# Experts' gates spread by transfers through outside memory, batch 1's strips made on TensorE, and a new order of the steps

### Which function is being tuned?

```python
# layer 0: 15 routed experts of width 128, 3 chosen per token, and one shared expert
probs = softmax(xt @ router_W + router_b)
top_p, top_i = top_k(probs, 3)
cw = zeros((n, 15)); cw[token, top_i] = top_p            # the gates
h = relu(einsum('nd,edh->neh', xt, eW1) + eb1)
ye = einsum('neh,ehd->ned', h, eW2) + eb2
y = einsum('ned,ne->nd', ye, cw) + relu(xt @ sW1 + sb1) @ sW2 + sb2

# layer 1: 64 routed experts of width 32, 8 chosen, gates normalised; two shared of width 256
h = silu(xf @ W1[e] + B1[e]) @ W2[e] + B2[e]
y = sum over e of cw[:, e] * h  +  the two shared experts
```

### Which lines change?

The gates, once transposed, are kept whole in float32 and written to outside memory by SyncE (`gw`); eight transfers per stage (`gb`) read them back, each spread over 128 partitions for two pieces, into a new pool of four buffers. The selection matmuls, the gates' low part (`cslo`) and the split of the second bias are gone; the product with the second bias (`mf`) runs in float32, and the first products no longer wait for it. Layer 1's experts are put in another order, so that one transfer serves two pieces. Batch 1 makes its strips as batch 0 does (`DIRECT = 2`). Priorities and pool sizes are new. Cut to its core:

```diff
-         ... "pair": 4, "norm": 16, "front": 1, "hold": 2, "turn": 1, "A": 5, "B": 5}
+         ... "pair": 5, "gate": 4, "norm": 16, "front": 1, "hold": 2, "turn": 1, "A": 4, "B": 4}
-OFFSETS = [0, 8239, 24478, 40717, 56957, 75196, 88435, 94675]
+OFFSETS = [0, 15569, 32138, 54707, 78276, 101845, 126414, 142983]
-BIAS = {"r3": -2000, "vc": 5000, "rstd": -1000, "half": -12000, ...
+BIAS = {"w0": 8000, "nm": 8000, "r1": 4000, "stack1": 1000, "tx": 3000, "weights": -8000, "ea": -3000, "dh": -3000,
+        "r2": -8000, "ed": 8000, "kv": -8000, "rows": 3000, "pk": -1000}
-STICK = 2000
+STICK = 1000
-DIRECT = 1
+DIRECT = 2
...
-        add("ACT", "cshi", (m,), 270, [("ct", (m,))])
-        add("DVE", "cslo", (m,), 448, [("cshi", (m,))], give=[("bank", ("ct", m))])
+        add("ACT", "cshi", (m,), 270, [("ct", (m,))], give=[("bank", ("ct", m))])
+        add("SP", "gw", (m,), 600, [("cshi", (m,))], late=2200)
+        for g in range((NROUTED[m] + 1) // 2):
+            add("SP", "gb", (m, g), 600, [("gw", (m,))], take=[("gate", (m, g))], late=3000)
-        add("PE", "mf", (m,), 460, [("cslo", (m,))], take=[("bank", ("moe", m))])
+        add("PE", "mf", (m,), 435, [("cshi", (m,))], take=[("bank", ("moe", m))])
-            add("PE", "eu", (m, e), 432 + 117 * routed, [("pair", (m, e // 2)), ("mf", (m,)), ("tc", (n,))],
+            add("PE", "eu", (m, e), 432, [("pair", (m, e // 2)), ("tc", (n,))],
-                add("DVE", "eg", (m, e), 335, [("ea", (m, e))], give=[("bank", ("eu", m, e))])
-            add("PE", "ed", (m, e), 446, [("eg" if routed else "ea", (m, e))] ,
+                add("DVE", "eg", (m, e), 335, [("ea", (m, e)), ("gb", (m, e // 2))], give=[("gate", (m, e // 2))])
+            add("PE", "ed", (m, e), 446, [("eg" if routed else "ea", (m, e))] + ([] if e else [("mf", (m,))]),
...
         for b in range(2, NB):
-            find["load", (b,)].behind.append(("out0", (b - 1, 1)))
+            find["load", (b,)].behind.append(("out0", (b - 1, 1)) if b > DIRECT else ("rows", (b - 2, 0, 0)))
+        for b in range(NB):
+            for u in (0, 1):
+                find["pv", (b, 0, u)].behind.append(("ds", (DIRECT - 1, 1, NC - 1, 1)))
+                find["kv", (b, u)].behind.append(("ds", (DIRECT - 1, 1, NC - 1, 1)))
...
+            def gw(b, m):
+                for s, v in still(sp, "cshi", b, m):
+                    sp.wait_ge(s, v)
+                sp.dma_start(gates_out[m][:, :], CS[m][0:NEXPERTS[m], :]).then_inc(s_gates_out, 16)
+
+            def gb(b, m, g):
+                for s, v in still(sp, "gw", b, m):
+                    sp.wait_ge(s, v)
+                k = inst("gate", b, m, g)
+                vacated(sp, "gate", b, m, g)
+                if m == 0:
+                    n = min(2, E0 - 2 * g)
+                    src = gates_out[0][2 * g:2 * g + n, :].unsqueeze(0).to_broadcast([P, n, S])
+                    sp.dma_start(gates[k][:, 0:n, :], src).then_inc(s_gates[k], 16)
+                else:
+                    src = gates_out[1][8 * g:8 * g + 8, :].rearrange("(j c) n -> j (c n)", c=2).unsqueeze(1).to_broadcast([4, HR, 2 * S])
+                    sp.dma_start(gates[k][:, :, :].rearrange("p c n -> p (c n)"), src).then_inc(s_gates[k], 16)
...
             def mf(b, m):
-                    for x, part in enumerate((b2hi[m], b2lo[m])):
-                        ins = pe.matmul(dst[:, t * C:(t + 1) * C], CS[m][:, t * P:(t + 1) * P], part[:, :], start=t == 0 and x == 0,
-                                        stop=False, skip_group_check=True)
+                    ins = pe.matmul(dst[:, t * C:(t + 1) * C], CS[m][:, t * P:(t + 1) * P], col(("eb2", "fb2")[m]), start=t == 0,
+                                    stop=False, skip_group_check=True)
...
             def eu(b, m, e):
-                ins = pe.matmul(dst[:, 0:S], expert(b, m, e)[:, 0:C], page(b, "xT", (1, 6)[m])[:, :], start=True, stop=True)
-                if e < NROUTED[m]:
-                    if m == 0:
-                        lhs = pick0[:, e:e + 1].to_broadcast([P, P])
-                    else:
-                        lhs = pick1[:, 4 * e:4 * e + 4, :].rearrange("p e d -> p (e d)")
-                    ins = pe.matmul(dst[:, S:2 * S], lhs, CS[m][:, :], start=True, stop=True)
-                return ins
+                return pe.matmul(dst[:, 0:S], expert(b, m, e)[:, 0:C], page(b, "xT", (1, 6)[m])[:, :], start=True, stop=True)
...
             def eg(b, m, e):
+                for s, v in still(dve, "gb", b, m, e // 2):
+                    dve.wait_ge(s, v)
-                return dve.tensor_tensor(g[:, :], bank(b, "eu", m, e)[:, S:2 * S], g[:, :], ALU.mult)
+                return dve.tensor_tensor(g[:, :], gates[inst("gate", b, m, e // 2)][:, e % 2, :], g[:, :], ALU.mult)
```

More of the change, by code:

```diff
@@ L64 @@
 POOLS = {"bank": 8, "sums": 1, "moe": 1, "page": 31, "stage": 2, "slot0": 2, "slot1": 5, "probs": 3, "X": 6, "ctx": 6,
-         "V0": 2, "V1": 2, "negmax": 4, "rr": 2, "pair": 4, "norm": 16, "front": 1, "hold": 2, "turn": 1, "A": 5, "B": 5}
+         "V0": 2, "V1": 2, "negmax": 4, "rr": 2, "pair": 5, "gate": 4, "norm": 16, "front": 1, "hold": 2, "turn": 1, "A": 4, "B": 4}
 MOST = 9
 BRIEF = ("low", "S", "mhl", "G", "yT", "br", "X1")
-OFFSETS = [0, 8239, 24478, 40717, 56957, 75196, 88435, 94675]
[L69 to L72, removed]
+OFFSETS = [0, 15569, 32138, 54707, 78276, 101845, 126414, 142983]
+BIAS = {"w0": 8000, "nm": 8000, "r1": 4000, "stack1": 1000, "tx": 3000, "weights": -8000, "ea": -3000, "dh": -3000,
+        "r2": -8000, "ed": 8000, "kv": -8000, "rows": 3000, "pk": -1000}
 SWITCH = 20000
@@ L88 @@
 STACK1 = 3
-DIRECT = 1
+DIRECT = 2
 BORROWS = 1
-BY_DMA = ("load", "weights", "store", "out0", "back0", "stack1", "rows", "pair")
+BY_DMA = ("load", "weights", "store", "out0", "back0", "stack1", "rows", "pair", "gw", "gb")
 class Step:
@@ L156, in moe @@
         add("PE", "ct", (m,), 200, [("r3", (m,))], take=[("bank", ("ct", m))])
-        add("ACT", "cshi", (m,), 270, [("ct", (m,))])
-        add("DVE", "cslo", (m,), 448, [("cshi", (m,))], give=[("bank", ("ct", m))])
+        add("ACT", "cshi", (m,), 270, [("ct", (m,))], give=[("bank", ("ct", m))])
+        add("SP", "gw", (m,), 600, [("cshi", (m,))], late=2200)
+        for g in range((NROUTED[m] + 1) // 2):
+            add("SP", "gb", (m, g), 600, [("gw", (m,))], take=[("gate", (m, g))], late=3000)
         for g in range(NEXP[m] // 2):
-            add("POOL", "pair", (m, g), 530, [("ro", (m,))], take=[("pair", (m, g))], late=2800)
-        add("PE", "mf", (m,), 460, [("cslo", (m,))], take=[("bank", ("moe", m))])
+            add("POOL", "pair", (m, g), 530, [("ro", (m,))], take=[("pair", (m, g))], late=3300)
+        add("PE", "mf", (m,), 435, [("cshi", (m,))], take=[("bank", ("moe", m))])
         for e in range(NEXP[m]):
             routed = e < NROUTED[m]
-            add("PE", "eu", (m, e), 432 + 117 * routed, [("pair", (m, e // 2)), ("mf", (m,)), ("tc", (n,))],
+            add("PE", "eu", (m, e), 432, [("pair", (m, e // 2)), ("tc", (n,))],
                 take=[("bank", ("eu", m, e)), ("page", ("G", m, e))], give=[("page", ("xT", n))])
-            add("ACT", "ea", (m, e), 360, [("eu", (m, e))], give=[] if routed else [("bank", ("eu", m, e))],
+            add("ACT", "ea", (m, e), 360, [("eu", (m, e))], give=[("bank", ("eu", m, e))],
                 table=("relu", "silu")[m] if m else None)
             if routed:
-                add("DVE", "eg", (m, e), 335, [("ea", (m, e))], give=[("bank", ("eu", m, e))])
-            add("PE", "ed", (m, e), 446, [("eg" if routed else "ea", (m, e))] ,
+                add("DVE", "eg", (m, e), 335, [("ea", (m, e)), ("gb", (m, e // 2))], give=[("gate", (m, e // 2))])
+            add("PE", "ed", (m, e), 446, [("eg" if routed else "ea", (m, e))] + ([] if e else [("mf", (m,))]),
                 give=[("page", ("G", m, e)), ("pair", (m, e // 2))], behind=[("ed", (m, e - 1))] if e else [])
@@ L185, in chain @@
                     add("PE", "ds", (a, c, i), 440, [("cc" if a * i else "tc", (0,))],
-                        take=[("bank", ("ds", a, c, i)), ("page", ("low", a, c, i))] + ([("slot0", (a,))] if c == i == 0 else []),
+                        take=[("bank", ("ds", a, c, i)), ("page", ("low", a, c, i))] + ([("slot1", ("first", a)) if b == BORROWS else ("slot0", (a,))] if c == i == 0 else []),
                         give=[("page", ("cT" if a * i else "xT", 0))], behind=[("ds", (a, 0, 0))] if c or i else [])
@@ L548, in build @@
         mask_qk = sb("mask_qk", [P, P], BF16)
-        pick0 = sb("pick0", [P, E0], F32R)
-        pick1 = sb("pick1", [P, E1, HR], F32R)
         sum_lhs = sb("sum_lhs", [P, NC, HR])
@@ L553, in build @@
         bias_p = col("bp")
-        b2hi = [sb(f"b2hi{m}", [P, C], F32R) for m in (0, 1)]
-        b2lo = [sb(f"b2lo{m}", [P, C], F32R) for m in (0, 1)]
         X = several("X", [P, T, C])
@@ L583, in build @@
         cw = expl
-        CS = [sb(f"CS{m}", [P, S], F32R) for m in (0, 1)]
```

(69 more changed lines are left out.)

### Where does the old version spend its time?

The page is one execution under the profiler, slowest core; times in us unless marked ns, Lnnn a source line. Parts: engine busy times, 40 slices in busy tenths (PEclk is TensorE's granted clock), DMA queues, the critical chain, the costliest instruction groups (busy, mean ns, idle before and its releaser), DMA issues.

```text
span 1129.5 us, 24370 instructions
## 1 busy us (share of the span) xinstructions
PE 1012.7 (90%) x9564; PEld 791.3 (70%) x9564; DVE 718.9 (64%) x1968; ACT 667.6 (59%) x1448; POOL 340.3 (30%) x566
## 2 busy tenths in 40 slices
PE   5668969998989899999999869889999999999988
PEld 4346657577668667779876747756887778877877
DVE  6665765867837885766754945495656656565442
ACT  4445545575575556764776378347666658566543
POOL 6122322323422512442422116133242343202221
PEclk9686969999999899999999989999999999999998
DMA  6423173164164525264246503624362360742332
GB/s 245 140 94 122 43 180 106 42 183 107 46 171 133 125 55 122 59 155 122 62 111 178 172 12 88 198 67 105 85 166 63 91 159 26 186 91 77 99 96 63
DMA packets 46739, 125.53 MB, mean 111 GB/s; under 512 B 12704, under 2 KB 17824, under 8 KB 46368
## 3 DMA queue, kind: packets, MB, share of 16 engines
q1 hardware_dynamic: 34336, 85.69, 28.8%
q0 software_dynamic: 11520, 37.76, 11.7%
q10 hardware_dynamic: 768, 0.53, 0.2%
HBM read 59.44 MB, written 13.11 MB: 64 GB/s over the span
## 4 chain that ended last, share of the span: by engine, by line
PE 49%; DVE 20%; DMA 11%; ACT 9%; SPq 6%; issue 2%; ACTq 1%; POOL 1%; POOLq 0%; DVEq 0%
PE bank L1292 9%; PE bank L1279 9%; DVE t_negmax L1668 8%; ACT t_probs L1473 5%; DMA t_pair<-in_pieces 5%; SPq L807 4%; PE bank L1164 3%; PE bank L1343 3%; DVE t_negmax L1667 3%; PE bank L1127 3%; PE bank L1215 2%; PE bank L1190 2%; PE bank L1285 2%; DMA t_slot1q<-t_page 2%; PE bank L1386 2%
## 5 line engine op out<-in xcount | busy, mean ns | idle before, releaser
L1473 ACT ACTIVATE t_probs<-bank 128x512 f32<-128x512 f32 (+1 forms) x512 | 254.7, 591 | 64.5 <-PE bank L1152 40.0
L1668 DVE TENSOR_REDUCE t_negmax<-bank 128x2 f32<-128x512 f32 x384 | 245.3, 684 | 38.9 <-PE bank L1127 27.1
L1523 ACT ACTIVATE t_page<-bank,t_resident 128x256 f32<-128x256 f32 x288 | 131.9, 477 | 144.7 <-PE bank L1285 125.3
L1771 DVE TENSOR_TENSOR t_page<-bank,t_page 128x256 f32<-128x256 f32 x248 | 101.2, 422 | 141.3 <-ACT t_page L1523 136.0
L1279 PE MATMUL bank<-t_page,t_pair 128*128 128x256 f32 x576 | 176.4, 400 | 15.6 <-DMA t_pair<-in_pieces 14.2
L1292 PE MATMUL bank<-t_pair,t_page 128*128 128x128 f32 x1152 | 158.3, 278 | 3.5 <-DVE t_page L1771 3.1
L1292 PEld LDWEIGHTS bank<-t_pair,t_page 128*128 128x128 f32 x1152 | 143.9, 192 | 14.5 <-DVE t_page L1771 5.9
L994 POOL DMA_DIRECT2D t_pair<-in_pieces x144 | 79.7, 556 | 180.1 <-PE bank L1292 179.7
L884 POOL TENSOR_TENSOR t_rstd<-t_ve,t_minus_half 128x2 f32<-128x2 f32 x80 | 56.6, 710 | 231.7 <-DVE t_ve L1599 160.4
L1285 PE MATMUL bank<-t_CS,t_pick 128*128 128x256 f32 x248 | 120.4, 485 | 0.0
L1279 PEld LDWEIGHTS bank<-t_page,t_pair 128*128 128x128 f32 x576 | 92.5, 199 | 27.6 <-DMA t_pair<-in_pieces 18.0
(11 more groups left out here) (160 smaller groups left out, 1693.1 us busy)
## 6 DMA issues: line engine op xcount, KB each, us to landing
t_pair<-in_pieces POOLq DMA_DIRECT2D x144, 256.0 KB, 3.6
t_slot1q<-t_stage_hi SPq DMA_DIRECT2D x128, 128.0 KB, 2.6
t_slot1k<-t_stage_hi SPq DMA_DIRECT2D x128, 128.0 KB, 2.5
t_slot1q<-t_stage_lo SPq DMA_DIRECT2D x64, 128.0 KB, 2.7
t_slot1k<-t_stage_lo SPq DMA_DIRECT2D x64, 128.0 KB, 2.5
hold<-t_stage_hi SPq DMA_DIRECT2D x28, 256.0 KB
t_slot0q<-hold SPq DMA_DIRECT2D x12, 512.0 KB, 4.3
t_slot0k<-hold SPq DMA_DIRECT2D x12, 512.0 KB, 5.1
```

Source lines behind the costliest of these rows:

```text
L1473: return act.activation(probs[inst("probs", b, a, h // 4)][:, h % 4, 0:n], bank(b, "sb", a, h)[:, 0:n], ACT.Exp, scale=scale)
L1523: return act.activation(page(b, "G", m, e)[:, :], bank(b, "eu", m, e)[:, 0:S], f, bias=col(bias, e, 1))
L1668: return dve.tensor_reduce(to[:, 0:T, x], src[:, :].rearrange("p (t n) -> p t n", t=T), AX.X, ALU.max, negate=True)
L1771: return dve.tensor_tensor(g[:, :], bank(b, "eu", m, e)[:, S:2 * S], g[:, :], ALU.mult)
```

### How long did it take before?

| | before |
| --- | --- |
| median time | 1127.83 us |
| the profiled execution's own time | 1131.19 us |
| its span | 1129.5 us |
| TensorE busy | 1012.7 us, 90% |
| VectorE busy | 718.9 us, 64% |
| ScalarE busy | 667.6 us, 59% |
| GpSimd busy | 340.3 us, 30% |
| mean granted TensorE clock | 0.958 of full speed |
| moved by transfers | 125.53 MB, mean 111 GB/s |
| chain that ended last | TensorE 49%, VectorE 20%, transfers 11%, ScalarE 9%, SyncE's queue 6% |

### What did the forecast say?

TensorE was taken to bound the kernel where the change acts, busy 1012.7 of 1129.5 us. Selections giving back 28.5 us, less 7 for strips, left about 22, mostly expected to show: 1105 us, range 1083 to 1126.

### Faster or slower?

New time over old: 1.0445, so slower.

The changed kernel takes 1178.88 us (median of four, 1173.38 to 1186.01) where the kernel before took 1128.34 us in the same series: 1.0445 times as long, 95% interval 1.0383 to 1.0507. It is slower by about 50 us, and the forecast was 1105 us.

The account below looks back on a forecast made before the run.

Parts of the forecast that it names:

- The forecast's sum on TensorE: On TensorE, 248 selections at 0.115 us give back 28.5 us, batch 1's strips add 7 us, leaving about 22 us saved.
- The first products no longer wait for the gates, so they can run ahead while the spread values land; only the second products wait.: In the expert stages, first products run ahead during the gate transfers, so most of the 22 us saved should show.
- The strongest way to a slower time: SyncE's in-order queue: gates 3 us late in sixteen stages cost 48 us against 22 saved, near 1153 us; slower overall 0.13.
- A few microseconds either way from the new order: Across the kernel, the new order of steps was to shift the time by only a few microseconds, faster or slower.

### Why was the prediction wrong?

The main cause of the outcome is one transfer's shape. Layer 1's gates were read back by transfers whose source has 4 outer and 32 inner rows (the narrow transfers), and those kept as many as four of the sixteen transfer engines busy (share 0.25 where nothing else ran), so that each landed about 3 us after the one before. With the same bytes laid out as 32 outer and 4 inner rows (the spread transfers), and the same instructions in the same order, the kernel took 1102.67 us in place of 1178.88: 76 us, more than the whole loss of 50. (Each set against the kernel before in its own series, 50.5 us slower and 22.1 faster, the difference is 73.) VectorE's wait for these transfers fell from 98.2 to 21.3 us.

Where the gain sits can be read from the two traces, whose instruction lists are the same and whose spans differ by 73.3 us. TensorE idles 161.4 us with the narrow transfers and 109.6 with the spread ones, 52 us less; and its busy time is 1014.6 against 993.1 us, 21.5 us less for the same work, at a mean granted clock of 0.938 against 0.963. In the last stage the clock stood at 1.00 in the stretch from 1143 to 1147 us, in which TensorE was busy for only 0.51 of 4 us, and it was 0.50 (1.2 GHz) from 1151 to 1164 us; eight second-product matmuls took 2.07 us there, where the same stage with spread transfers has them at 1.05. So part of the idle time was paid a second time in slower products.

The Trainium skill has the rule, in "DMA: Bandwidth & Descriptors", under "Why a DMA increments its semaphore by 16 and not by 1": the number of engines is the largest one up to 16 that divides the slowest dimension, other than one of size 1, of both sides. For a source of 4 by 32 rows that gives four, and the trace agrees with its share of 0.25; for 32 by 4 it gives sixteen, and the share was 0.98. The same section of the Trainium skill also says that such a transfer takes the lowest-numbered engines, by which the attention's small row transfers, four partitions each, would share the gates' four; no run here shows which engines they were.

Point by point:

- The forecast's sum on TensorE was: a selection matmul, which had spread the gates on TensorE, costs 0.115 us, 248 of them give back 28.5 us, batch 1's strips add 7, and about 22 us are left. It agrees with what was measured: with spread transfers TensorE was busy for 993.1 us against 1012.7 before, 19.6 less, and batch 1's strips took 7.6 us. The selections were not priced by themselves. That the kernel then took 1102.67 us, 2 us from the forecast of 1105, is in part luck: with the gates' bytes taken away it took 1080.43, so the spread transfers still cost 22 us, which the forecast put at nothing, and about as much was gained that it had not counted either (TensorE idled 91.5 us without the bytes, 109.6 with them, 116.8 in the kernel before).
- "The first products no longer wait for the gates, so they can run ahead while the spread values land; only the second products wait." This is the step that failed. It set the gates' 33 MB beside the 125.5 MB that were moved before, put the time of the transfers themselves at nothing, and never asked how one transfer is split. Running ahead covers a delay once. Eight transfers 3 us apart take 24 us, while the 20 pieces of a layer-1 stage need about 18 (an estimate from the kernel before, where a first and a second product together took some 0.88 us); in the last stage the nine first products that the order put ahead were done at 1143 us, and from then on TensorE went at the pace of the gates.
- The strongest way to a slower time was seen, but with another mechanism: SyncE's in-order queue, with gates 3 us late in sixteen stages, 1153 us. The queue was not it. With all issues and waits kept and only the bytes cut to one partition (the true gates left out) the kernel took 1080.43 us. Nor was it all sixteen stages: VectorE waited 98.2 us for layer 1's gates and 29.5 for layer 0's, whose transfers have 128 outer rows. And the slow transfers did more than delay the gates: 4 KB of score maxima issued right behind four of them landed 13 us later, and TensorE's wait for such rows in layer 1 was 24.7 us in all with the narrow transfers and 6.7 with the spread ones.
- "A few microseconds either way from the new order" was too small a term. With the gates' part undone and the rest kept (but for the pool of weight pairs, back at its old size) the kernel took 1165.19 us; with the spread gates alone under the old priorities 1164.29; with the strips alone under the old priorities 1166.02: each 34 to 38 us slower than the kernel before in its series. The planner makes a new order for each list of steps, so each of these runs carries a new order too; which part of the loss is the order's own was not separated. That the whole with spread transfers came out near the forecast may mean that the new priorities suit the whole, which is not shown.

### What carries over to other kernels?

Before a transfer that spreads a few rows over many partitions goes into a kernel, look at its outermost dimension on both sides, and make it large (32 and 128 rows did well here, 4 did not), by renumbering the partitions in the weights if need be; a busy share that stands at an exact fraction such as 0.25 while only that transfer runs is a sign of the fault. Weigh a new transfer not only by its bytes against the mean load, but by how long one takes against the work that it feeds. And where an order is planned from priorities, undoing one part of a change makes another order, so compare kernels whose instruction lists are the same.

### What did the runs show of the hardware that was not expected?

Transfers of 256 KB from outside memory, laid out with 4 outer rows, landed about 3 us apart, at a busy share of 0.25 and 90 GB/s with four in flight, while the same bytes with 32 outer rows came at 374 GB/s and a share of 0.98. Small transfers on the same queue suffered with it: 4 KB landed 13 us after their issue. And 32 MB of well spread gate transfers still cost 22 us in a kernel whose transfer engines were busy for about half the time on the mean (the shares of its queues sum to 49.9%; 1102.67 against 1080.43 us with the bytes taken away).
